# The bias of nine of 25 logit blocks: added by VectorE in the eviction, from rows repeated on all partitions

## The diff under test

Blocks 2, 5, 8, ..., 23 and 24 get no bias matmul; the first matmul of such a block starts its bank. Their bias comes as f32 rows that nine DMAs repeat on all 128 partitions (2 KB a partition, 848 bytes for the last block), in the queue of the weight loads, four ahead of weight unit 12 of the projection and five ahead of unit 34. VectorE adds it while it evicts the block. The other 16 blocks keep their bias matmuls, in four groups, and ScalarE's eviction. The last four stores move to SyncE's queue.

```diff
-BIAS_P, BIAS_N = NBLK, NCOL
+SUM_BLOCKS = tuple(range(2, NBLK - 1, 3)) + (NBLK - 1,)
+PE_BLOCKS = tuple(n for n in range(NBLK) if n not in SUM_BLOCKS)
+BIAS_P, BIAS_N = len(PE_BLOCKS), NCOL
-BIAS_COLS = NBLK // QUARTERS * NCOL + LAST_COLS
+BIAS_GROUPS = [PE_BLOCKS[i:i + QUARTERS] for i in range(0, len(PE_BLOCKS), QUARTERS)]
+EARLY_WIDE = 4
+WIDE_AFTER = {E_UNITS + 12: range(EARLY_WIDE), E_UNITS + 34: range(EARLY_WIDE, len(SUM_BLOCKS))}
+DVE_STORES = NBLK - 5
...
+def bias_group_at(n):
+    return next((g for g in BIAS_GROUPS[1:] if g[-1] - QUARTERS - 1 == n), None)
...
+        wide_bias = [wide_first[:, i, :] for i in range(EARLY_WIDE)] + [wgate_sb[:, i, :] for i in range(len(SUM_BLOCKS) - EARLY_WIDE)]
...
         @block.sync
+            def load_wide(which):
+                if which.start >= EARLY_WIDE:
+                    sp.wait_ge(gate_done, KT)
+                else:
+                    sp.wait_ge(unit_used, 1)
+                for i in which:
+                    cols = block_cols(SUM_BLOCKS[i])
+                    sp.dma_start(wide_bias[i][:, 0:cols],
+                                 b_wide[:, i * NCOL:i * NCOL + cols].partition_broadcast(P)).then_inc(wide_loaded, 16)
+            def store_tail(first, blocks):
...
+                sp.wait_ge(block_taken, taken_before(first + blocks))
+                sp.wait_ge(block_summed, summed_before(first + blocks))
...
+                    if step in WIDE_AFTER:
+                        load_wide(WIDE_AFTER[step])
                     load_unit(step)
...
+            store_tail(DVE_STORES, 2)
+            for n in range(NBLK - 3, NBLK):
+                store_tail(n, 1)
...
         @block.scalar
...
-                if n // 2 >= STAGE and half == 0:
+                if n // 2 >= STAGE:
                     act.wait_ge(stored[s], 16 * (n // 2 // STAGE))
...
-                    if w == 2 * n + PARTS and n >= 2 and n % 2 == 0 and n < NBLK - 1:
+                    if w == 2 * n + PARTS and n >= 2 and n % 2 == 0 and n <= DVE_STORES:
                         store(n - 2, 2)
-                take_logits(n)
-                if n >= NBLK - 3:
-                    store(n, 1)
+                if n in PE_BLOCKS:
+                    take_logits(n)
...
         @block.vector
+            def sum_logits(n):
+                s, half, cols, i = n // 2 % STAGE, n % 2, block_cols(n), SUM_BLOCKS.index(n)
+                dve.wait_ge(unit_used, E_UNITS + (n + 1) * KT // 2)
...
+                if n // 2 >= STAGE:
+                    dve.wait_ge(stored[s], 16 * (n // 2 // STAGE))
+                nc.vector.tensor_tensor(stage[:, s, half * NCOL:half * NCOL + cols], logits[n % 8][:, 0:cols],
+                                        wide_bias[i][:, 0:cols], ALU.add).then_inc(block_summed, 1)
...
-            for u in range(E_UNITS + PARTS - 1, UNITS):
-                split_low(u)
+            split_low(E_UNITS + PARTS - 1)
+            for n in range(NBLK):
+                if 2 * n + PARTS < W_UNITS:
+                    split_low(E_UNITS + 2 * n + PARTS)
+                if n in SUM_BLOCKS:
+                    sum_logits(n)
+                if 2 * n + PARTS + 1 < W_UNITS:
+                    split_low(E_UNITS + 2 * n + PARTS + 1)
...
         @block.tensor
-            def add_bias(first):
+            def add_bias(group):
+                g = BIAS_GROUPS.index(group)
+                for r, n in enumerate(group):
+                    wait_bank(n)
+                    rows = slice(QUARTER * r, QUARTER * r + 3)
+                    nc.tensor.matmul(logits[n % 8][:, 0:NCOL], ones[rows, :],
+                                     bias_row[rows, g * NCOL:(g + 1) * NCOL], start=True, stop=False)
...
-            add_bias(0)
+            pe.wait_ge(gate_ready, 1)
+            add_bias(BIAS_GROUPS[0])
             for n in range(NBLK):
-                if n % QUARTERS == QUARTERS // 2 and n + QUARTERS // 2 < NBLK - 1:
-                    add_bias(n + QUARTERS // 2)
+                if bias_group_at(n):
+                    add_bias(bias_group_at(n))
+                if n in SUM_BLOCKS:
+                    wait_bank(n)
...
-                    nc.tensor.matmul(to, mix_high[:, k, :], w_high, start=False, stop=False)
+                    nc.tensor.matmul(to, mix_high[:, k, :], w_high, start=k == 0 and n in SUM_BLOCKS, stop=False)
```

More of the change, by code:

```diff
@@ L57 @@
 LAST_COLS = ITEMS - (NBLK - 1) * NCOL
-BIAS_P, BIAS_N = NBLK, NCOL
+SUM_BLOCKS = tuple(range(2, NBLK - 1, 3)) + (NBLK - 1,)
+PE_BLOCKS = tuple(n for n in range(NBLK) if n not in SUM_BLOCKS)
+BIAS_P, BIAS_N = len(PE_BLOCKS), NCOL
 QUARTERS = 4
 QUARTER = P // QUARTERS
-BIAS_COLS = NBLK // QUARTERS * NCOL + LAST_COLS
+BIAS_GROUPS = [PE_BLOCKS[i:i + QUARTERS] for i in range(0, len(PE_BLOCKS), QUARTERS)]
+BIAS_COLS = len(BIAS_GROUPS) * NCOL
+WIDE_COLS = (len(SUM_BLOCKS) - 1) * NCOL + LAST_COLS
 E_UNITS = HI // 2
@@ L88 @@
 STORES = [sum(i % STAGE == s for i in list(range(NBLK // 2)) + [NBLK // 2 - 1, NBLK // 2]) for s in range(STAGE)]
-assert NBLK % QUARTERS == 1 and ROWS == P and TILE_IDS <= P and HI % 2 == 0 and TAIL < PARTS
+assert len(PE_BLOCKS) % QUARTERS == 0 and SUM_BLOCKS[-1] == NBLK - 1 and ROWS == P and TILE_IDS <= P and HI % 2 == 0 and TAIL < PARTS
 assert SEQ < RETR_WEIGHT and TOPK < RETR_WEIGHT
@@ L94 @@
          + (3 * 4 + 4 * 2) * 2 * ROWS + 2 * HI * ROWS)
-SPARE = EARLY - 4 * (EXTRA * 2 * HID + STAGE * 2 * NCOL + 2 * HID + 5 * KT * ROWS) - 2 * (BIAS_COLS + 3 * BIAS_N)
+SPARE = EARLY - 4 * (EXTRA * 2 * HID + STAGE * 2 * NCOL + 2 * HID + 5 * KT * ROWS) - 2 * (BIAS_COLS + 3 * BIAS_N) - 4 * EARLY_WIDE * NCOL
 def group_tables(g):
@@ L105, in act_fixes, with taken_before, summed_before @@
     return sum(h <= g for h in ACT_GROUPS)
+def taken_before(n):
+    return sum(b < n for b in PE_BLOCKS)
+def summed_before(n):
+    return sum(b < n for b in SUM_BLOCKS)
 def block_cols(n):
     return NCOL if n < NBLK - 1 else LAST_COLS
+def bias_group_at(n):
+    return next((g for g in BIAS_GROUPS[1:] if g[-1] - QUARTERS - 1 == n), None)
 def raw_slot(u):
@@ L134, in load_order, with build @@
     return units[:GATE_AFTER + 1] + ["gate"] + units[GATE_AFTER + 1:]
-def build(nc, ids, emb, w_rec, b_rec, w_gate, b_gate, w_proj, b_proj, out):
+def build(nc, ids, emb, w_rec, b_rec, w_gate, b_gate, w_proj, b_proj, b_wide, out):
     bias_dram = nc.dram_tensor("bias_dram", (3, BIAS_P * BIAS_N), BF16, kind="Internal").ap()
@@ L185, in build @@
             raw_extra = sb("raw_extra", [P, EXTRA, 2 * HID], F32, later)
+            wide_first = sb("wide_first", [P, EARLY_WIDE, NCOL], F32, later)
             bias_row = sb("bias_row", [P, BIAS_COLS], BF16, later)
@@ L280, in build @@
         mix_low_ready = sem("mix_low_ready")
+        wide_loaded = sem("wide_loaded")
+        block_summed = sem("block_summed")
         block_taken = sem("block_taken")
@@ L296, in load_unit @@
                 sp.dma_start(raw_of(u)[:, 0:width(u)], src[:, 0:width(u)]).then_inc(raw_loaded[raw_slot(u)], 16)
+            def load_wide(which):
[8 more added lines that the diff above has]
+            def store_tail(first, blocks):
+                s = first // 2 % STAGE
+                sp.wait_ge(block_taken, taken_before(first + blocks))
+                sp.wait_ge(block_summed, summed_before(first + blocks))
+                half, cols = first % 2, sum(block_cols(n) for n in range(first, first + blocks))
+                sp.dma_start(out[:, first * NCOL:first * NCOL + cols],
+                             stage[:, s, half * NCOL:half * NCOL + cols]).then_inc(stored[s], 16)
             sp.dma_start(raw_ids[:, :], ids).then_inc(ids_loaded, 16)
@@ L310, in _ @@
                         sp.dma_start(bias_sb[0:BIAS_P, :], b_proj).then_inc(small_loaded, 16)
+            store_tail(DVE_STORES, 2)
+            for n in range(NBLK - 3, NBLK):
+                store_tail(n, 1)
+            for s in range(STAGE):
+                sp.wait_ge(stored[s], 16 * STORES[s])
         @block.gpsimd
@@ L377, in load_bias @@
                 act.wait_ge(bias_stored, 16)
-                whole = bias_dram[:, 0:(NBLK - 1) * NCOL].rearrange("j (n c) -> j n c", c=NCOL)
+                whole = bias_dram.rearrange("j (n c) -> j n c", c=NCOL)
                 for r in range(QUARTERS):
-                    act.dma_start(bias_row[QUARTER * r:QUARTER * r + 3, 0:NBLK // QUARTERS * NCOL],
+                    act.dma_start(bias_row[QUARTER * r:QUARTER * r + 3, :],
                                   whole[:, r::QUARTERS, :]).then_inc(bias_loaded, 16)
-                act.dma_start(bias_row[0:3, NBLK // QUARTERS * NCOL:], bias_dram[:, (NBLK - 1) * NCOL:ITEMS])\
-                    .then_inc(bias_loaded, 16)
             def mix_top(o):
@@ L400, in store @@
                 s = first // 2 % STAGE
-                act.wait_ge(block_taken, first + blocks)
+                act.wait_ge(block_taken, taken_before(first + blocks))
+                act.wait_ge(block_summed, summed_before(first + blocks))
```

(47 more changed lines are left out.)

## The computation

```python
# 1024 rows; sequence_ids (1024, 200); retrieved (1024, 50); embeddings (12500, 512), all f32
pooled = seq_emb.sum(axis=1) / denom          # masked gather and mean
user_rep = pooled @ W_rec.T + b_rec
retrieved = item_embeddings[retrieved_indices].mean(axis=1)
gate = sigmoid(concat([user_rep, retrieved], axis=1) @ gate_W.T + gate_b)
fused = gate * user_rep + (1.0 - gate) * retrieved
logits = fused @ proj_W.T + proj_b            # (1024, 12500)
```

## Where the time went without the edit

| what | value |
|---|---|
| time, median of 3 | 204.06 us (204.0 to 204.37) |
| profiled execution | 203.96 us, its span 202.2 us |
| PE, DVE, ACT busy | 195.3, 161.2, 157.3 us |
| granted TensorE clock by core | 0.997 to 1.0 |
| DMA | 61.38 MB, mean 304 GB/s |
| w_proj loads of 512 KB | x48; those issued in 160 to 175 us land after 24.8 us (median); the last starts at 167.0 us |
| last two loads, 212 KB each | land after 21.6 us (median) |
| fastest of 40 slices of 0.375 us in 160 to 175 us | 437 GB/s |

### Profiler output for the unedited kernel

The page is one execution under the profiler, slowest core; times in us unless marked ns, Lnnn a source line. Parts: engine busy times, 40 slices in busy tenths (PEclk is TensorE's granted clock), DMA queues, the critical chain, the costliest instruction groups (busy, mean ns, idle before and its releaser), DMA issues.

```text
span 202.2 us, 3009 instructions; the slowest of 8 cores (201.6 to 202.2 us)
## 1 busy us (share of the span) xinstructions
PE 195.3 (97%) x1120; PEld 156.9 (78%) x1120; DVE 161.2 (80%) x215; ACT 157.3 (78%) x215; POOL 1.4 (1%) x9
## 2 busy tenths in 40 slices
PE   7988899999999999999999999999999999999993
PEld 2376778788888888888888899878788787878883
DVE  5999988988899877787777515787888889887970
ACT  4999989977777777768787256588989898898961
POOL 2000000000000000000000000000000000000000
PEclk9999999999999999999999999999999999999999
DMA  2999999999999999999999999999999999999733
GB/s 40 302 326 279 353 323 287 339 336 330 334 319 323 304 344 327 333 310 326 321 337 318 342 339 328 329 302 332 326 325 336 314 298 306 287 311 335 285 120 119
DMA packets 17207, 61.38 MB, mean 304 GB/s; under 512 B 2172, under 2 KB 2831, under 8 KB 16936
## 3 DMA queue, kind: packets, MB, share of 16 engines
q1 hardware_dynamic: 15006, 54.63, 85.5%
q10 hardware_dynamic: 2186, 6.55, 8.3%
HBM read 54.70 MB, written 6.48 MB: 303 GB/s over the span
## 4 chain that ended last, share of the span: by engine, by line
PE 86%; DVE 9%; issue 1%; DMA 1%; ACT 0%; DVEq 0%
PE psum L700 44%; PE psum L821 12%; PE psum L825 11%; PE psum L822 11%; DVE lo_word L535 4%; DVE hi_word L525 3%; PE psum L804 2%; PE psum L798 2%; PE psum L787 2%; PE psum L689 2%; DVE lo_word L551 2%; PE psum L724 1%; DMA raw_ids<-ids 1%; DVE item L501 0%; PE psum L793 0%
## 5 line engine op out<-in xcount | busy, mean ns | idle before, releaser
L569 DVE TENSOR_TENSOR low<-raw,high 128x1024 fp32r<-128x1024 f32 x81 | 98.7, 1220 | 6.8 <-ACT high L367 5.8
L367 ACT ACTIVATE high<-raw 128x1024 fp32r<-128x1024 f32 x81 | 85.8, 1059 | 23.1 <-PE psum L700 17.5
L700 PE MATMUL psum<-high,weight 128*128 128x512 f32 x196 | 53.0, 390 | 0.2 <-DVE weight L556 0.2
L700 PE MATMUL psum<-low,weight 128*128 128x512 f32 x196 | 52.7, 389 | 0.0
L700 PEld LDWEIGHTS psum<-high,weight 128*128 128x128 f32 x196 | 36.6, 188 | 8.2 <-ACT counts L336 0.7
L700 PEld LDWEIGHTS psum<-low,weight 128*128 128x128 f32 x196 | 36.8, 188 | 7.7
L821 PE MATMUL psum<-high,weight 128*128 128x512 f32 (+1 forms) x100 | 39.2, 392 | 0.0
L825 PE MATMUL psum<-high,weight 128*128 128x512 f32 (+1 forms) x100 | 38.5, 385 | 0.0
L822 PE MATMUL psum<-low,weight 128*128 128x512 f32 (+1 forms) x100 | 38.5, 385 | 0.0
L563 DVE CAST weight<-counts 128x256 fp32r<-128x256 uint8 x47 | 13.6, 290 | 13.2 <-ACT high L367 13.0
L569 DVE TENSOR_TENSOR low<-raw_extra,high 128x1024 fp32r<-128x1024 f32 (+1 forms) x18 | 20.7, 1154 | 3.5 <-ACT high L367 3.2
(11 more groups left out here) (67 smaller groups left out, 81.9 us busy)
## 6 DMA issues: line engine op xcount, KB each, us to landing
raw<-emb SPq DMA_DIRECT2D x49, 512.0 KB, 16.4
raw<-w_proj SPq DMA_DIRECT2D x32, 512.0 KB, 20.4
raw_extra<-w_proj SPq DMA_DIRECT2D x16, 512.0 KB, 18.5
logits<-stage ACTq DMA_DIRECT2D x11, 512.0 KB, 9.1
wgate_sb<-w_gate SPq DMA_DIRECT2D x1, 2048.0 KB, 20.1
wrec_sb<-w_rec SPq DMA_DIRECT2D x1, 1024.0 KB, 22.4
logits<-stage ACTq DMA_DIRECT2D x2, 256.0 KB, 2.5
raw_extra<-w_proj SPq DMA_DIRECT2D x2, 212.0 KB, 21.6
```

The lines of the kernel that those rows point to most:

```text
L367: nc.scalar.activation(high[:, u % PARTS, 0:width(u)], raw_of(u)[:, 0:width(u)], ACT.Copy).then_inc(high_ready, 1)
L569: nc.vector.tensor_tensor(low[:, u % PARTS, 0:width(u)], raw_of(u)[:, 0:width(u)], high[:, u % PARTS, 0:width(u)].bitcast(F32), ALU.subtract)\
L700: last = nc.tensor.matmul(to, weight[:, u % PARTS, t, which, :], part[:, u % PARTS, t * HID:(t + 1) * HID], start=tile == 0 and part is hi ...
```

## On the chip

New time over old: 1.0436, so slower.

The changed kernel takes 212.81 us (median of 6, 212.36 to 214.12) against 204.06 us (median of 6, 203.9 to 204.58): ratio 1.0436, 95% interval 1.041 to 1.0463, 8.75 us slower. The profiled execution took 212.36 us, its slowest core spans 210.6 us, and 63.51 MB are moved instead of 61.38 MB.

The account below looks back on a forecast made before the run. Late weights in a full DMA queue were to starve TensorE: 7.1 us of delay less 2.1 us of reserve, 5.0 us later, gave 209.1 us; 437 GB/s gave 207.1. It took 208.0 us, range 202.9 to 210.3.

Parts of the forecast that it names:

- The gain on TensorE: In the projection, two bias groups fewer and four matmuls for five in the last take 1.1 us off TensorE's chain.
- VectorE: In the projection, nine evictions of about 0.6 us add 5.4 us over 70 us, bringing VectorE near 95%, full but sufficient.
- Main cause: In the weight queue, which has no idle time, repeated bias rows delay later weights; TensorE starves, ending 5.0 us later.
- 2.2 MB at about 310 GB/s delay every later weight by 7.1 us: In the weight queue during the projection, the repeated bias rows were priced by bytes at the stretch's rate: 7.1 us.
- The sum: At the projection's end, 7.1 us of weight delay less 2.1 us of reserve: 5.0 us later, giving 209.1 us.
- The reserve of 2.1 us: Last full projection unit: landing at 191.8 us plus two splits gives 194.1, against TensorE's start on it at 196.21 us.
- The bound by 437 GB/s: For the added loads in the weight queue, the rate of single short slices: delay 5.1 us, time 207.1 us.
- The rival: In the projection, extra packets slip in beside the weights, TensorE keeps 1.1 us: 203.0 us; chance of faster 0.24.

## Afterwards

### Why the prediction was wrong in size and right in direction

The kernel became 8.75 us slower because the nine loads that repeat bias rows on all partitions stand ahead of weight loads in a queue whose DMA engines are always busy: the weights of the last 16 units landed 9 to 15 us later than before in the mean of the cores, and TensorE ran out of them. The prediction had this cause and took too small a delay.

**The gain on TensorE (right).** Two bias groups fewer were to save 1.1 us. With the nine loads of repeated rows left out, the changed kernel spans 200.9 us on cores at full clock where the kernel before spans 202.0 us.

**VectorE (right).** Nine evictions of about 0.6 us were to fill it without stopping anything. An eviction took 0.68 to 0.69 us, VectorE was busy 18.35 us of 20 between 150 and 170 us, TensorE was still busy 20.00 of 20, and without the loads the change wins. Once TensorE is starved, an eviction can stand ahead of a split: the low part of unit 45 waited behind the eviction at 200.18 us, and TensorE's first matmul on it began 0.47 us after the matmul before, where its pace is 0.23 us. That is 0.24 us, an effect of the starving and not its cause.

**Main cause (right in kind).** The nine loads lie in SyncE's queue ahead of the weights and the DMA engines have no idle time, so every later weight lands later and TensorE starves: ScalarE waited twelve times, 12.9 us in total, for weight units, from 175.89 us on, where it had waited for none. Put into the kernel before, with nothing reading them, the loads alone cost 4.0 us of span on a chip with more reserve, and 9.8 us where the projection is cut to half its computation, so that the weight stream sets the end (208.57 against 198.76 us).

**The step that failed: "2.2 MB at about 310 GB/s delay every later weight by 7.1 us".** The term is too small, and it is not one delay for all weights. From the kernel before to the changed one, as means of the eight cores, the landing moved by 4.0 us for unit 12, behind the first four loads, by 14.5 us for unit 34, behind all nine, by 11.6 us for unit 44 and by 9.2 us for unit 47, the last full one. The last figures come back to the engine time of the loads that follows here; why the units just behind the second group are pushed back further is open. In the kernel with half of the projection's computation the same loads put the end 9.8 us later.

The sum took the price of a byte as fixed. It isn't. The nine loads are 1152 packets, and by the packet records of the changed kernel these took 9.9 us of the 16 engines (mean of the eight cores, 8.2 to 11.8) where the sum had 7.1. A packet of 4 KB, as the weights have, took 200 ns in the mean with the loads and 201 ns without, so the weights' own packets were not slowed. A 2 KB packet of the repeated rows took 140 ns, 0.70 of that for half the bytes. When 128 different rows of 2 KB were read in the place of one row 128 times, at the same sizes and places, it took 120 ns and the nine loads 8.1 us of the engines (two runs, 7.3 to 8.7 on their 16 cores), against 10.2 and 10.4 us with the repeated row in the runs beside them, and the span on three pairs at full clock was 204.1 instead of 206.0 us. So of the 2.8 us over the sum's 7.1, about 1 us is there with distinct rows too, in packets of half the size, and about 2 us go with reading one row over and over. Why such reads are slower no run here shows.

The rates say the same: with the repeated rows the mean of the eight cores fell from 337 to 309 GB/s between 100 and 120 us and from 306 to 286 GB/s between 145 and 165 us, at a DMA share of 0.97 to 1.01 on all cores but one (0.88 in the second stretch). These two stretches of 20 us lack 0.56 and 0.40 MB, 3.1 us at 310 GB/s; with 2.13 MB of new bytes at the same rate, 6.9 us, that is 10.0 us. The slowest cores, before and then after:

```profile
100.00:120.00 20.00, 20.00 (x103) 16.96 (x102) 12.01 (x18) 11.53 (x19) 0.00 (x0) 1.00 1.01 333
145.00:165.00 20.00, 20.00 (x93) 15.66 (x92) 17.04 (x14) 17.49 (x22) 0.00 (x0) 1.00 0.99 302
```

```profile
100.00:120.00 20.00, 20.00 (x103) 16.92 (x102) 12.14 (x18) 11.67 (x19) 0.00 (x0) 1.00 1.01 320
145.00:165.00 20.00, 20.00 (x91) 16.12 (x90) 17.88 (x18) 16.57 (x19) 0.00 (x0) 1.00 0.99 287
```

Of the full stream the Trainium skill, "HBM Reference", section "Specifications (TRN2)", says that the two cores of a memory domain share its bandwidth and get about 358 GB/s each when both stream. The rows of the kernel before agree with a ceiling near it: 337 GB/s as the mean of all cores from 100 to 120 us, with the engines busy all the time.

**The reserve of 2.1 us (right for the last full unit, which did not set the end).** That unit landed at 191.57 us in the kernel before, near the 191.8 us of the sum, and TensorE began it at 196.21 us; with 2.4 us from landing to first matmul, as unit 44 took in the changed kernel, 2.2 us were to spare. The unit that set the end is number 44, whose reserve the prediction had not worked out. It landed at 186.25 us before, TensorE began it at 192.13 us, and by the same 2.4 us its reserve was 3.5 us. In the changed kernel it landed at 197.93 us, 11.7 us later, and TensorE began it at 200.32 us, 8.2 us later, which is 11.7 - 3.5, and had 7.4 us of matmuls left. Put into the sum these two give 204.06 + 8.2 = 212.3 us, 0.5 us under the measured 212.81. On another chip 1.05 MB of the same loads cost nothing at full clock, and all nine only 4.0 us, so there the reserve was larger. Why it differs by some microseconds from chip to chip is open.

**The bound by 437 GB/s (wrong side).** The forecast was pulled from 209.1 down to 208.0 us by the fastest slices of 0.375 us. From 100 to 120 us the stream ran at 337 GB/s in the mean of the cores, from 145 to 165 us at 306, and the extra loads lowered both.

**The rival (fell).** Waiting in the memory that lets extra packets slip in beside the weights would have given 203.0 us. Some waiting may well be in the share (a 4 KB packet of the kernel before took 159 ns in the median and 201 ns in the mean), but the extra packets did not slip in beside the others: they pushed the weights back by the figures above.

### What to carry to other kernels

Where a DMA share is near 1.0 and a load takes 20 us to land, as here, added bytes delay what stands behind them in the queue, however small the gain they buy elsewhere. Price them by the time that their packets will take and not by their bytes alone; a price by the rate of the stretch is a lower bound if the packets are smaller than those that it was read from, or one row is read for many partitions. Compare the price with the reserve of several late units, not only the last, and with the gain: here 1.1 us of TensorE were bought with 2.2 MB. A change that trades TensorE's time for traffic can win on a core at a low clock and lose on one near full clock, so look at the granted clock of each core before comparing.

### What the runs showed of the hardware

- A load that repeats one 2 KB row on 128 partitions costs more than its bytes: 2.2 MB of such loads put the end of a full weight stream 9.8 us later, 4.4 us per MB, where the stream moved a MB in 3.2 us at 310 GB/s. Of the same packets with distinct rows each took 120 ns in the mean, with the repeated row 140.
- Cores pay differently for it. With the nine loads of repeated rows in the kernel before, unread, one core of each pair needed 11.7 to 12.3 us of its 16 engines for them and moved 271 to 279 GB/s from 145 to 165 us; the other needed 8.1 to 8.9 us and moved 322 to 327 GB/s. With distinct rows all eight needed 7.5 to 8.4 us.
- The clock decides the sign. On one chip, cores with a mean clock of 0.92 (0.81 in the projection) spanned 212.3 us with the change and 213.6 us without it, those at 0.96 spanned 207.4 and 208.0 us, and those at 0.97 spanned 206.9 and 206.1 us. On the chip with all cores near 1.0 the change cost 8.75 us. On cores at 0.81 TensorE is busy 20.00 of 20 us with 79 to 82 matmuls where 91 to 93 run at full clock: it is the limit there, with the weights in time.
